# A seventh state of the second sequence on ScalarE, its homes and additions, the norm between the scans, and three low parts on VectorE

## The edit

Seven of the second sequence's states are ScalarE's where there were six; state 6 joins and one unit of state 7 becomes one of state 9. The turns have homes by name, among them the first sequence's xc and zs, and their additions come at states 8, 9, 11, 13 and 15 (8, 11, 14 and 15 before). In the first sequence one unit moves from state 0 to 2. The second sequence's first norm is done between scans of the first sequence in place of ahead of them. Three absolutes of the first softplus are computed by VectorE as 2 relu(y) less y. The first load comes in two halves. The low parts of weights 2, 3 and 7 are computed by VectorE. Places in the order of small pieces shift by a few units.

```diff
-SHARED = (((0, 3, 7, 13), (0, 3, 7, 11), (0, 3, 7, 12), (0, 3, 7, 12)), ((1, 3, 7, 10, 12, 14), (1, 3, 7, 10, 12, 14), (1, 3, 7, 10, 12, 14), (1, 3, 7, 10, 12, 14)))
-
-SUM_AT = ((7, 12, 16), (8, 11, 14, 15, -1))
+SHARED = (((0, 3, 7, 13), (0, 3, 7, 11), (2, 3, 7, 12), (0, 3, 7, 12)), ((1, 3, 6, 7, 10, 12, 14), (1, 3, 6, 7, 10, 12, 14), (1, 3, 6, 7, 10, 12, 14), (1, 3, 6, 9, 10, 12, 14)))
+
+SUM_AT = ((7, 12, 16), (8, 9, 11, 13, 15, NEVER))
+
+HOMES = (('part_sum', 'work_a', 'part', 'part'), ('part_sum', 'zs', 'xc', 'work_b', 'part', 'work_b', 'part'))
...
-    XN_FLIP = (1, 2)
+    XN_FLIP = (8, 9)
...
-    RSTD = 51
+    RSTD = 49
...
+    NEXT_STATS = (-1, -1, 0, 1)
+    NEXT_RSTD = 1
+    NEXT_XS = (3, 4, 5, 6)
...
+    def home_of(m, home):
+
+        par = 1 - m
+        return {"part_sum": part_sum, "part": part, "work_a": turns_of(work_a), "work_b": turns_of(work_b),
+                "delta": turns_of(delta[:, par]), "xc": turns_of(xc[:, par]), "zs": turns_of(zs[:, par]), "u_t": u_t[:, par]}[home]
...
-        sp.dma_start(x2[:, 0], x_v[0]).then_inc(xs_loaded[0], 16)
+        sp.dma_start(x2[:, 0, 0:2], x_v[0][:, 0:2]).then_inc(x_half_loaded, 16)
+        sp.dma_start(x2[:, 0, 2:4], x_v[0][:, 2:4]).then_inc(xs_loaded[0], 16)
...
-                    nc.gpsimd.dma_start(part_sum[:, :, :], turn_in[m][k][:, :, :], accum_op=ALU.add).then_inc(part_added, 16)
+                    nc.gpsimd.dma_start(part_sum[:, :, :], home_of(m, HOMES[m][k])[:, :, :], accum_op=ALU.add).then_inc(part_added, 16)
...
-            if q == RSTD:
-                act.wait_ge(mv_done, TT * (s + 1))
-                nc.scalar.activation(lnv[:, :], mv[:, :, 1], ACT.Ln, bias=eps[:, 0:1]).then_inc(lnv_done, 1)
-                act.wait_ge(lnv_done, s + 1)
-                nc.scalar.activation(rstd[:, :], lnv[:, :], ACT.Exp, scale=-0.5).then_inc(rstd_done, 1)
+            if q == (RSTD if s == 0 else NEXT_RSTD):
+                for half in range(2 if s == 0 else 1):
+                    js = slice(2 * half, 2 * half + 2) if s == 0 else slice(0, TT)
+                    act.wait_ge(mv_done, 2 * half + 2 if s == 0 else TT * (s + 1))
+                    nc.scalar.activation(lnv[:, js], mv[:, js, 1], ACT.Ln, bias=eps[:, 0:1]).then_inc(lnv_done, 1)
+                    act.wait_ge(lnv_done, s + half + (1 if s == 0 else 2))
+                    nc.scalar.activation(rstd[:, js], lnv[:, js], ACT.Exp, scale=-0.5).then_inc(rstd_done, 1)
...
-            elif (m, k) == (0, 1):
-                act.wait_ge(delta_ready, DC)
-            elif (m, k) == (1, 2):
-                act.wait_ge(oproj_done, 2)
             elif in_buffer_before(m, k):
                 act.wait_ge(part_added, 16 * (sums_to(*in_buffer_before(m, k)) + 1))
+            elif (m, HOMES[m][k]) == (0, "work_a"):
+                act.wait_ge(delta_ready, DC)
+            elif (m, HOMES[m][k]) == (1, "work_b"):
+                act.wait_ge(oproj_done, 2)
+            elif (m, HOMES[m][k]) == (1, "zs"):
+                act.wait_ge(g_done, DC)
+            elif m == 1:
+                act.wait_ge(u_ready, DC)
             act.wait_ge(ht_done, flips_to(m, n) - DC + i + 1)
-            nc.scalar.activation(turn_in[m][k][:, i], ht_ps[i % 2], ACT.Copy, scale=scale).then_inc(part_ready, 1)
+            nc.scalar.activation(home_of(m, HOMES[m][k])[:, i], ht_ps[i % 2], ACT.Copy, scale=scale).then_inc(part_ready, 1)
...
+            if c in ABS_ON_DVE:
+                act.wait_ge(abs_first, ABS_ON_DVE.index(c) + 1)
+                nc.scalar.activation(sp_abs[:, c], sp_abs[:, c], ACT.Exp, bias=b_dt[:, c:c + 1], scale=-1.0).then_inc(exp_ready, 1)
+            else:
+                act.wait_ge(abs_ready, c + 1 - len(ABS_ON_DVE))
+                nc.scalar.activation(sp_abs[:, c], sp_abs[:, c], ACT.Exp, scale=-1.0).then_inc(exp_ready, 1)
...
+                    for j in range(TT):
+                        if m == 0 and DC * n + i == NEXT_STATS[j]:
+                            next_stats(j)
+                        if m == 0 and DC * n + i == NEXT_XS[j]:
+                            normalise(1, (j,))
...
+        def first_abs(c):
+
+            dve.wait_ge(relu_ready, c + 1)
+            nc.vector.scalar_tensor_tensor(sp_abs[:, c], sp_relu[:, c], 2.0, bx_ps[c][:, :], ALU.mult, ALU.subtract)                .then_inc(abs_first, 1)
...
+        def next_stats(j):
+
+            if j == 0:
+                dve.wait_ge(xs_loaded[1], 16)
+                dve.wait_ge(mv_done, TT)
+                dve.wait_ge(xn_done, TT)
+            nc.vector.bn_stats(stats[:, j], x2[:, 1, j]).then_inc(st_done, 1)
+            dve.wait_ge(st_done, TT + j + 1)
+            pass_waits(dve, dve_passed)
+            nc.vector.bn_aggr(mv[:, j], stats[:, j]).then_inc(mv_done, 1)
...
-WARM_AT_START = 21
-START_ACT = [('abs', 0), ('abs', 1), ('exp', 0), ('ln', 0), ('bc', 0), ('exp', 1), ('ln', 1), ('abs', 2), ('exp', 2), ('ln', 2), ('u', 0), ('abs', 3), ('decay', 0), ('exp', 3), ('u', 1), ('ln', 3), ('decay', 1), ('decay', 2), ('u', 2), ('u', 3), ('decay', 3), ('norm', 0)]
...
+WARM_AT_START = 26
+START_ACT = [('exp', 0), ('ln', 0), ('bc', 0), ('exp', 1), ('ln', 1), ('exp', 2), ('ln', 2), ('u', 0), ('abs', 3), ('exp', 3), ('u', 1), ('ln', 3), ('decay', 0), ('decay', 1), ('decay', 2), ('u', 2), ('decay', 3), ('u', 3)]
+START_DVE = [('a', 0), ('conv', 0), ('conv', 1), ('conv', 2), ('conv', 3), ('z', 0), ('centre', 0), ('relu', 0), ('abs', 0), ('relu', 1), ('abs', 1), ('delta', 0), ('relu', 2), ('abs', 2), ('z', 1), ('delta', 1), ('relu', 3), ('delta', 2), ('z', 2), ('z', 3), ('delta', 3), ('st', 0), ('st', 1), ('v', 0)]
...
-AFTER_POOL = [(-1, 'split', 0), (-1, 'split', 1), (-1, 'split', 2), (1, 'split', 3), (1, 'split', 4), (6, 'split', 5), (7, 'split', 6), (9, 'split', 7)]
...
+AFTER_POOL = [(-1, 'split', 0), (-1, 'split', 1), (3, 'split', 4), (6, 'split', 5), (7, 'split', 6)]
...
+AFTER_DVE = [(-1, 'prep', 12), (-1, 'tail', 6), (-1, 'tail', 7), (-1, 'tail', 11), (-1, 'tail', 8), (-1, 'tail', 12), (-1, 'tail', 9), (-1, 'tail', 13), (-1, 'tail', 15), (-1, 'prep', 14), (-1, 'tail', 27), (-1, 'tail', 28), (-1, 'tail', 29), (-1, 'tail', 31), (-1, 'split', 2), (0, 'tail', 32), (1, 'tail', 35), (1, 'tail', 36), (1, 'tail', 41), (2, 'split', 3), (3, 'norm', 0), (3, 'norm', 2), (5, 'prep', 1), (5, 'prep', 2), (6, 'prep', 4), (8, 'prep', 6), (8, 'prep', 7), (8, 'split', 7), (9, 'prep', 8), (10, 'prep', 9), (10, 'prep', 10), (11, 'prep', 11), (12, 'prep', 12), (14, 'prep', 14)]
...
```

More of the change, by code:

```diff
@@ L78, in sums_to, with left @@
     return SUMS_TO[m] + sum(summed(m, t) for t in range(1, k))
+def left(m, home):
+    return max([sums_to(m, k) + 1 for k in range(1, TURNS[m]) if HOMES[m][k] == home and summed(m, k)], default=0)
 def turn_done(m, k):
     return PS_TO[m] + max(on_act(m, SHARED[m][i][k], i) for i in range(DC)) + 1
+ABS_ON_DVE = (0, 1, 2)
 LORA_SCALE = 2.0
@@ L180, in mamba_phase @@
     xs_loaded = [sem(f"xs_loaded{s}") for s in range(SEQS)]
+    x_half_loaded = sem("x_half_loaded")
+    abs_first = sem("abs_first")
     dve_passed = sem("dve_passed")
@@ L254, in mamba_phase @@
     DT = (36, 40, 43, 45)
[L255 to L260, removed]
+    BC_IN = 42
+    U_FLIP = (47, 50, 53, 59)
+    XN_COPY = (8, 9)
+    X_COPY = (13, 16, 18, 23)
     Z_COPY = (52, 54, 59, 65)
-    SILU = 29
+    SILU = 28
     DT_COPY = 35
-    BC_COPY = 42
+    BC_COPY = 39
     SOFTPLUS = (35, 38, 41, 44)
@@ L278, in mamba_phase @@
     Y1_0 = (6, 7, 8, 9)
+    NEXT_STATS = (-1, -1, 0, 1)
+    NEXT_RSTD = 1
+    NEXT_XS = (3, 4, 5, 6)
     Y1 = ((6, 7, 8, 9), (6, 7, 8, 9))
     DELTA = (45, 49, 51, 57)
-    STATS = (30, 31, 38, 42)
     STATS2_0 = (24, 25, 29, 30)
-    STATS2 = ((22, 25, 29, 32), (27, 28, 31, 35))
+    STATS2 = ((22, 25, 30, 33), (27, 28, 31, 35))
     RESIDUAL = ((35, 36, 37, 38), (41, 41, 41, 41))
@@ L302, in in_bank_before, with turns_of @@
         return (*older[-1], i + 2) if older else None
-    a_turn = work_a.rearrange("p c t -> p (c t)").rearrange("p (j d) -> p j d", j=TT)
-    b_turn = work_b.rearrange("p c t -> p (c t)").rearrange("p (j d) -> p j d", j=TT)
-    turn_in = ((part_sum, a_turn, part, part), (part_sum, part, b_turn, part, b_turn, part))
+    def turns_of(tile):
+        return tile.rearrange("p c t -> p (c t)").rearrange("p (j d) -> p j d", j=TT)
+    def home_of(m, home):
+        par = 1 - m
+        return {"part_sum": part_sum, "part": part, "work_a": turns_of(work_a), "work_b": turns_of(work_b),
+                "delta": turns_of(delta[:, par]), "xc": turns_of(xc[:, par]), "zs": turns_of(zs[:, par]), "u_t": u_t[:, par]}[home]
     weighed = [(k, n) for k in range(SEQS) for n in POOLED[k]]
@@ L312, in in_buffer_before @@
         turns = [(mo, ko) for mo in range(SEQS) for ko in range(1, TURNS[mo]) if (mo, ko) < (m, k)]
-        same = [(mo, ko) for mo, ko in turns if turn_in[mo][ko] is turn_in[m][k]]
+        same = [(mo, ko) for mo, ko in turns if HOMES[mo][ko] == HOMES[m][k] and (mo == m or HOMES[m][k] == "part")]
```

(81 more changed lines are left out.)

## The program it belongs to

```python
# x: 16 sequences x 512 tokens x 256
x = x + layernorm(mamba(layernorm(x)))
x = x + layernorm(ffn(layernorm(x)))

# mamba, 512 inner channels, 16 states
xc, z = split(x @ W_in.T); xc = silu(conv4(xc) + conv_b)
delta_low, Bm, Cm = split(xc @ W_x.T)            # 64, 16, 16
delta = softplus(delta_low @ W_dt.T + b_dt)
h[t] = exp(delta * A) * h[t-1] + delta * Bm * xc  # for each state
y = sum over states(h * Cm) + Dp * xc
out = y * silu(z) @ W_out.T

# ffn: 8 LoRA experts of rank 16 over a shared gated network of 1024, top 2
act = silu(x @ w_gate.T + d1) * (x @ w_up.T + d3)
out = sum over experts(weight * act) @ w_down.T + the low-rank second part
```

## Baseline

| what | value |
|---|---|
| median of 3 runs | 437.23 us (436.6 to 440.51) |
| profiled execution | 440.96 us, its span 439.2 us |
| spans of the 8 cores | 430.9 to 439.2 us |
| busy over the span | PE 383.8, DVE 326.6, ACT 242.8, POOL 248.1 us |
| VectorE scans | 128, mean 1202 ns |
| VectorE accumulations into y_acc | 44, mean 726 ns |
| PE busy from 350 to 400 us | 49.94 of 50 us |
| ACT busy from 200 to 250 us | 28.12 of 50 us |
| DMA share from 200 to 250 us | 0.66 |
| POOL low part of one weight, 128x1152 | 2.67 to 2.79 us |

### One profiled run, no edit

How to read it: one execution, slowest core, us unless ns; L and a number is a source line. 1 busy time by engine, 2 the same in 40 slices (tenths; PEclk the granted TensorE clock), 3 DMA queues, 4 the chain that set the end, 5 groups by cost and what they waited for, 6 DMA issues and landing times. The chain is left out here.

```text
span 439.2 us, 6186 instructions; the slowest of 8 cores (430.9 to 439.2 us)
## 1 busy us (share of the span) xinstructions
PE 383.8 (87%) x2039; PEld 302.7 (69%) x2039; DVE 326.6 (74%) x498; ACT 242.8 (55%) x382; POOL 248.1 (56%) x260
## 2 busy tenths in 40 slices
PE   7998898799999888975679469987999999999984
PEld 5445766566778687864568358765888778888873
DVE  3846999998999999899997956385376554453356
ACT  2658784878975738786376311765453326263332
POOL 0013595988995497997778350476466434425430
PEclk9876788768888888989699979999999999999998
DMA  7210014384724112245729893100000000001001
GB/s 191 82 51 2 0 36 86 88 165 99 162 43 95 45 26 46 51 103 113 164 53 191 197 267 107 49 1 0 1 1 1 0 1 1 0 14 35 0 1 49
DMA packets 11183, 28.76 MB, mean 65 GB/s; under 512 B 1712, under 2 KB 7088, under 8 KB 9104
## 3 DMA queue, kind: packets, MB, share of 16 engines
q0 software_dynamic: 2304, 16.78, 18.9%
q1 hardware_dynamic: 8848, 11.59, 9.4%
HBM read 10.48 MB, written 1.11 MB: 26 GB/s over the span
## 5 line engine op out<-in xcount | busy, mean ns | idle before, releaser
L785 DVE TENSOR_TENSOR_SCAN h<-da,bx_ps 128x512 f32<-128x512 f32 x128 | 150.5, 1202 | 3.9 <-PE ht_ps L893 2.4
L427 POOL TENSOR_SCALAR v<-u_t,bc 128x512 f32<-128x512 f32 x126 | 88.3, 802 | 33.0 <-PE bx_ps L893 29.9
L570 ACT ACTIVATE da<-delta,a_neg 128x512 f32<-128x512 f32 x128 | 86.7, 717 | 14.2 <-DVE h L785 14.0
L893 PE MATMUL bx_ps<-ident,v 128*128 128x128 f32 x512 | 85.6, 302 | 5.0 <-DVE h L785 4.0
L893 PEld LDWEIGHTS bx_ps<-ident,v 128*128 128x128 f32 x512 | 69.0, 156 | 25.3 <-issue 18.6
L893 PE MATMUL ht_ps<-ident,h 128*128 128x128 f32 x368 | 64.6, 306 | 24.5 <-DVE h L785 11.4
L1520 POOL TENSOR_TENSOR f_aw<-f_a,f_rw_all 128x512 f32<-128x512 f32 x31 | 40.1, 1296 | 66.4 <-DVE f_aw_parts L1969 40.2
L893 PEld LDWEIGHTS ht_ps<-ident,h 128*128 128x128 f32 x368 | 47.6, 155 | 32.6 <-DVE h L785 29.3
L1982 DVE TENSOR_TENSOR f_a<-f_silu,bx_ps 128x512 f32<-128x512 f32 x32 | 21.9, 685 | 59.2 <-PE bx_ps L2048 36.4
L2048 PE MATMUL bx_ps<-f_x_t,f_w 128*128 128x512 f32 x192 | 50.8, 399 | 0.6 <-DVE f_a L1982 0.6
L401 POOL TENSOR_TENSOR hc<-h,cb 128x1024 f32<-128x1024 f32 x18 | 42.2, 2361 | 1.5 <-issue 1.5
(11 more groups left out here) (234 smaller groups left out, 620.9 us busy)
## 6 DMA issues: line engine op xcount, KB each, us to landing
y_ds<-hc POOLq DMA_DIRECT2D x9, 1024.0 KB, 8.2
part_sum<-part POOLq DMA_DIRECT2D x4, 1024.0 KB, 8.3
f_raw_w<-in_w_f SPq DMA_DIRECT2D x5, 576.0 KB, 11.8
cb<-c_rows SPq DMA_DIRECT2D x9, 256.0 KB, 3.9
part_sum<-work_b POOLq DMA_DIRECT2D x2, 1024.0 KB, 12.6
x<-in_x SPq DMA_DIRECT2D x2, 512.0 KB, 6.3
w_in<-in_w_in SPq DMA_DIRECT2D x2, 512.0 KB, 7.1
part_sum<-work_a POOLq DMA_DIRECT2D x1, 1024.0 KB, 10.7
```

The lines of the kernel that those rows point to most:

```text
L427: nc.gpsimd.tensor_scalar(v[:, n % 2, j], u_t[:, par, j], bc[:, par, j, n:n + 1], 1.0, ALU.mult, ALU.mult).then_inc(v_ready, 1)
L570: nc.scalar.activation(da[:, n % 2, i], delta[:, par, i], ACT.Exp, scale=a_neg[:, i, n:n + 1])\
L785: nc.vector.tensor_tensor_scan(h[:, n % 2, i], da[:, n % 2, i], bx_ps[i][:, :], 0.0, ALU.mult, ALU.add).then_inc(scan_done, 1)
L893: last = nc.tensor.transpose(out[:, i * P:(i + 1) * P], b, ident[:, :])
```

## Timing with the edit

Slower: a run takes 1.8% more time than it did.

The changed kernel took 445.82 us (median of 4 runs, 444.29 to 446.73) against 436.92 us before (436.08 to 440.51): ratio 1.0184, 95% interval 1.0119 to 1.0249. It is slower. The two profiled executions lie closer together (440.96 us before, 444.29 us after), since that of before was its slowest and that of after its fastest. So the traces show where time went, and the medians show how much the slowest core lost.

The account below looks back on a forecast made before the run. VectorE was taken to bound both scans, and TensorE the end from about 300 us. Second sequence -2.7, start +0.5 and feed-forward -1 summed to about -3.2 us, or 434.0 us, range 429.5 to 438.5.

Parts of the forecast that it names:

- taking a seventh state's four accumulations off VectorE: Second sequence: four accumulations of 0.726 us leave VectorE, so later scans, GpSimd's additions and the hand-over come 2.7 us earlier.
- The start: Before the first scan: scans begin some 2 us earlier, postponed norm work costs 2 to 4; net 0.5 us lost.
- The feed-forward: Without GpSimd's low parts of weights 2 and 3, VectorE's slow operations there shorten; at most 1 us gained.
- The wait for the last addition: TensorE's wait of 3.55 us ahead of the first transposed sum was expected to stay.
- The way to a slower kernel: Full norm cost plus a late last addition would give about 440 us; slower by over 1% had chance 0.11.
- the norm's full cost: Second sequence's norm work, postponed into a stretch where VectorE has no idle time, might cost its full 4.4 us.
- The late landing: Second sequence: the fifth 1 MB addition, with DMA already 66% busy, might make the last one land 3 us later.

## Afterwards

### Why the prediction was wrong

The forecast was 434.0 us, a gain of 3.2 us; the kernel took 445.8 us against 436.9, outside the range.

- **The main cause of the loss is one VectorE instruction of 0.4 us that took 5.94 us.** The change left GpSimd late in the second sequence, so that eight of its weighings (u times B, the input of the scans) ran back to back (5.54 us) just where VectorE normalises the feed-forward's input; one of those four instructions started 0.25 us ahead of the run and ended 0.15 us behind it, and every scan behind it waited. The four states around it (8 to 11 of the second sequence) took 33.65 us instead of 27.1, on all eight cores. With those instructions one unit earlier and nothing else changed they took 28.5 us, the mean span of the cores fell from 438.5 to 434.9 us (435.8 before the change), and the ratio to the kernel before was 1.0051 in place of 1.0184, each on the chip of its own session.
- **The step that failed: taking a seventh state's four accumulations off VectorE was to bring every later scan 2.7 us earlier.** From the start of the second sequence's scans to its last scan the change took 110.2 us where 103.7 had been: 6.5 us lost. The accumulations did go (44 to 40), and states 0 to 7 took 1.5 us less (51.7 to 50.2 us). The forecast took the additions as free for GpSimd. They are not: the second, one state behind the first, holds its queue for 7.0 us until the first has landed, and the third waits 3.4 us more, mostly for ScalarE's last part. In the kernel before, with the second addition moved to that place alone, the wait was 6.8 us and the ratio 1.0049: little by itself. What it did to the meeting of two other instructions was the loss, and the forecast had no term for that, though its own rows held a hint: it read VectorE's slow operations beside GpSimd's (2.44 against 0.68 us) only as a gain in the feed-forward. Even with the slow instruction put right the same stretch took 104.8 us, 1.1 more than before: VectorE idled 1.2 us in states 8 to 11, where it had not idled at all, and small pieces moved into the last states (one f_select_t of 0.7 us). So the seventh state gave no gain there at all; what of that is the blocked queue wasn't separated.
- **The start came out about as forecast.** The forecast was a gain of 2 us and a bill of 2 to 4 for the second sequence's norm, done between scans. The first scan came 3.0 us earlier, states 0 to 3 took 2.7 us more, and states 4 to 15 another 1.0, for which it had no term. With the norm put ahead of the scans again states 0 to 3 fell to 21.7 us, the first scan came 2.2 us later, the spans were 2.3 us shorter in the mean, and the ratio was 1.0029. On that chip the changed kernel with only its first addition one state earlier had 1.010. So the norm between the scans is the second cause of the loss, of some 2 to 3 us.
- **The feed-forward was under-sized.** At most 1 us was forecast; the end became 4.5 us shorter. With the low parts back on GpSimd it was 3.1 us longer again. It isn't only TensorE's idle time there that counts: four residual instructions took 5.1 us before, 2.05 after and 4.46 with the low parts back. The forecast named another instruction, f_second_parts; it fell from 2.44 to 0.68 us, but stayed at 0.68 with the low parts back.
- **The wait for the last addition stayed**, as forecast, but shrank: 2.0 us in the mean of the cores after, 3.6 before.
- **The way to a slower kernel was named wrongly.** It put the loss into the norm's full cost of 4.4 us and the last addition landing 3 us late (about 440 us). The norm's bill was part of it, though smaller: between the scans its four normalisations took 0.39 us each, ahead of them 0.78. The late landing never came.
- **Part of the 8.9 us between the medians is TensorE's clock, for which the forecast had no term.** At a like clock the change's cores took 2 to 3 us more (438.4 to 440.6 us under a mean granted clock of 0.92, 433.2 to 436.4 above it), and all its executions had four to six cores in the lower group. With both faults mended, the slow instruction and the norm, the ratio was 1.0029 (0.9989 to 1.0069), and the gain still doesn't show: in nine executions 66 of 72 cores were under 0.92, where the kernel before had 16 of 120 on the same chip. At the same clock its cores were 1.9 and 2.9 us faster than before (436.2 and 438.1, 430.1 and 433.0 us; only six cores stand behind the 430.1). Why more cores fell to the lower clock isn't settled; on another chip none did, neither with the kernel before nor with the norm ahead alone. So how the loss of the slowest core divides between the slow instruction, the norm and the clock stays open.

### What to carry to other kernels

Before adding work to a queue that issues waiting DMAs in order, look up how long each takes to land (here 7 to 14 us a megabyte) and keep them that far apart, and then look what the late engine's work will newly run beside. Short VectorE instructions on SBUF are safest in stretches where GpSimd is idle by the trace: one unit's place was worth 5.1 us here, though another meeting with four weighings cost only 1.0. Compare kernels stretch by stretch over all cores, and cores at a like granted clock; the slowest core's span alone (3.4 us apart in the two profiles) would have hidden a 6.6 us loss and a 4.5 us gain.

### What the hardware showed

One fp32 tensor_scalar of VectorE, SBUF to SBUF, stood through eight consecutive GpSimd instructions (5.94 to 6.02 us for 0.4, on all eight cores). The Trainium skill, "SBUF — State Buffer", section "Who interferes with whom", says that a tensor_scalar can enter a mode in which VectorE and GpSimd contend for a shared port pair, that whichever issues first has it for the whole instruction and that the other fully blocks. The trace agrees that one blocks. Two things go beyond that. The blocked one had started 0.25 us earlier than the first weighing by the profile (whose times on GpSimd are rough), though within the issue of an accumulating DMA by GpSimd (222.66 to 223.55), and it was not let in between the eight, each of which the profile has starting 0.2 to 0.3 us ahead of the end of the one in front. In the kernel before with three f_xg (the feed-forward's normalised input) one unit later, weighings began 0.05 us behind the first of the three, no such issue was under way, and the delay was 0.3 us for VectorE and 0.45 for GpSimd. Whether the DMA issue makes the difference wasn't tried.
